# 64-dim attention heads of a two-layer adaLN transformer, two at a time on halves of the TensorE array

## The chip, the core and the metric

The kernel runs on one core of a Trainium2 chip. The metric is the device time of one execution in microseconds. The program runs 32 batch elements through the whole network; the weights are loaded once at the start.

## The reference, cut to what matters

Each batch element has 256 tokens of 128 features in fp32. It passes four blocks: A (causal attention, 8 heads of 64), B (two layers of local attention with 8 heads of 64, window 64, and a GEGLU part), C (attention with 16 heads of 8, not causal) and D (a gated part with weights and activations rounded to fp4 in blocks of 16). The change touches the attention of A and of both layers of B alone, which per head is

```
scores = q @ k.T                      # 256 x 256, K = 64
scores = where(mask, -big, scores)    # A: causal; B: window of 64 and the one before
attn   = softmax(scores) @ v          # 256 x 64
```

The mask is causal in all three, so the kernel computes scores of query tokens 0 to 127 against keys 0 to 127 (128 columns), and of query tokens 128 to 255 against keys 0 to 255 (256 columns): 384 columns per head.

## The kernel before, in words

Two lanes, `L` = 0 and 1, each take every second batch element; there are 16 turns of work, most of them in one loop. Each lane has its own tiles in SBUF and its own four PSUM banks of 512 fp32 columns. Every engine runs the instructions of both lanes in one fixed order: per lane the order is a list of steps (`sequence`, `turnover`), and `TURNS` says for each engine how many steps of lane 0, then of lane 1, then of lane 0 and so on follow each other. Lane 0 is a section ahead of lane 1 (`LEAD`). Semaphores order the engines: `filled` and `taken` count the uses of each bank (`is_filled`, `is_taken`, `is_free`; `bank_uses` lists which use has which bank).

An attention core of 8 heads (`core`) is three parts per head, in the order of `core`: scores of head h, turn (transpose) of the probabilities of head h - 2, values of head h - 3.

- Scores (L707, L708): TensorE adds the mask to the bank with a bf16 product of an identity and the mask, then q times k in fp32, once for the first 128 query tokens (128 columns) and once for the others (256 columns). q of two heads lies on the 128 partitions of `qT`, head 0 of the two on partitions 0 to 63. `kT` has a copy of its own for each half with zeros on the other half's partitions, so that a product over all 128 partitions gives one head's scores. An fp32 product shows in the trace as two MATMULs, each with its LDWEIGHTS. Scores use banks 0 and 1 in turn.
- VectorE takes two negated row maxima (L1079, L1081), ScalarE the exponentials with their sums (L912), VectorE the reciprocals of the sums (L1087), GpSimd scales the probabilities (L658, L660).
- Turn (L720): TensorE transposes three 128x128 blocks into bank 2, ScalarE copies them to `probsT` (L929).
- Values (L742, L744): v (64 columns stationary) times the transposed probabilities, 256 and 128 columns, into partitions 0 to 63 of bank 3 for even heads, 64 to 127 for odd ones. Four heads fill a bank, which VectorE copies to `oT` (`oT` lies in the tile `qk_sin`, L1098). L828 is the output projection that reads `oT`.

The keys come to `kT` by VectorE in block A (L1167) and by ScalarE in block B (L984), each in two instructions, one per half of the partitions.

Block C's core goes the same way with 16 heads of 8 (L701, L720, L736), with scores of 512 columns.

## Time and profile before

| | |
|---|---|
| Median of three runs | 5110.03 us (5107.34 to 5116.74) |
| Profiled execution, its own time | 5108.55 us |
| Its span, first to last instruction | 5106.7 us |
| TensorE busy (matmul) | 4460.4 us, 87% of the span |
| VectorE, ScalarE, GpSimd busy | 2959.6, 2868.9, 2013.8 us |
| Mean granted clock of TensorE | 0.969 of full |

In the trace a MATMUL's length is its latency: the next one starts before it ends. What one costs is the distance between two starts while TensorE is not waiting. PEld is TensorE's loading of stationary operands, which runs beside the products. The timeline merges instructions of one kind that follow each other in order of their start.

### The profile page before, as it was taken

The numbers are of one execution on the slowest core, as the hardware profiler recorded it, in microseconds if no ns is written. First come the engines' busy times: TensorE is split into PE (matmuls) and PEld (weight loads), VectorE is DVE, ScalarE is ACT, GpSimd is POOL, SyncE is SP. The second block draws the span as 40 slices with busy tenths as digits, with TensorE's granted clock in tenths as the row PEclk, the third lists the DMA queues.
The fourth block names the chain that finished last, engine by engine and source line by source line (L and its number), as shares of the span: only waits on it lengthen the run. The fifth ranks groups of instructions, "written<-read, shape, count | busy, mean of one in ns | idle before, by whom it ended". The sixth has DMA issues, their size and how long they took to land. (4 is left out here: it accounts for less than half of the span.)

```text
span 5106.7 us, 89683 instructions
## 1 busy us (share of the span) xinstructions
PE 4460.4 (87%) x22625; PEld 2931.2 (57%) x22625; DVE 2959.6 (58%) x8661; ACT 2868.9 (56%) x8676; POOL 2013.8 (39%) x3560
## 2 busy tenths in 40 slices
PE   4898898988989888898888989889898898988988
PEld 3565665655556555555656656566565565655555
DVE  4646566564665546566465655646656466565654
ACT  2555555555555555655556556556555555555554
POOL 1343433434343442434434334343343434334343
PEclk9999999999999999999999999999999999999999
DMA  2000000000000000000000000000000000000000
GB/s 67 1 2 5 1 5 2 2 5 1 6 1 2 5 1 6 1 4 3 1 6 1 5 2 1 6 1 5 2 2 5 1 5 2 2 5 1 3 1 3
DMA packets 29214, 22.90 MB, mean 4 GB/s; under 512 B 5906, under 2 KB 27772, under 8 KB 28668
## 3 DMA queue, kind: packets, MB, share of 16 engines
q1 hardware_dynamic: 28668, 16.39, 1.1%
q8 instruction: 249, 4.08, 0.3%
q14 instruction: 297, 2.43, 0.2%
HBM read 12.19 MB, written 4.19 MB: 3 GB/s over the span
## 5 line engine op out<-in xcount | busy, mean ns | idle before, releaser
L658 POOL TENSOR_TENSOR probs<-probs,rz 128x128 f32<-128x128 f32 (+1 forms) x1280 | 646.8, 505 | 2257.0 <-DVE rz L1087 2254.4
L912 ACT ACTIVATE probs<-bank,negmax 128x256 f32<-128x256 f32 (+1 forms) x2560 | 1107.8, 441 | 748.4 <-DVE negmax L1076 408.9
L929 ACT ACTIVATE probsT<-bank 128x384 f32<-128x384 f32 (+1 forms) x1280 | 675.8, 534 | 327.4 <-PE bank L720 326.7
L708 PE MATMUL bank<-kT,qT 128*128 128x128 f32 (+1 forms) x3072 | 747.6, 342 | 0.0
L720 PE MATMUL bank<-ident,probs 128*128 128x128 f32 x4352 | 684.4, 277 | 64.3 <-POOL probs L660 34.4
L720 PEld LDWEIGHTS bank<-ident,probs 128*128 128x128 f32 x4352 | 511.0, 141 | 299.9 <-POOL probs L660 122.4
L1076 DVE TENSOR_REDUCE negmax<-bank 128x2 f32<-128x512 f32 x512 | 350.1, 689 | 489.7 <-PE bank L701 487.4
L660 POOL TENSOR_SCALAR probs<-probs,rz 128x256 f32<-128x256 f32 x1280 | 630.2, 492 | 0.0
L701 PE MATMUL bank<-k_heads,q_c 128*128 128x256 f32 x2048 | 557.7, 396 | 47.7 <-POOL k_heads L645 45.3
L625 POOL TENSOR_TENSOR qk_cos<-qk_cos,qk_sin 128x512 f32<-128x512 f32 x256 | 325.0, 1270 | 594.5 <-DVE qk_sin L1207 594.5
L1079 DVE TENSOR_REDUCE negmax<-bank 128x1 f32<-128x128 f32 x768 | 222.1, 289 | 575.0 <-PE bank L708 570.7
L912 ACT ACTIVATION_READ_ACCUMULATOR probs<-bank,negmax 128x1 f32 x2560 | 516.8, 202 | 0.0
L708 PEld LDWEIGHTS bank<-kT,qT 128*128 128x128 f32 x3072 | 469.7, 193 | 33.2 <-issue 5.0
L736 PE MATMUL bank<-probsT,v_c 128*32 128x256 f32 x2048 | 481.1, 385 | 0.0
L768 PE MATMUL bank<-wqkv_b,shifted 128*128 128x512 f32 x768 | 415.7, 659 | 55.5 <-DVE shifted L1188 53.1
L701 PEld LDWEIGHTS bank<-k_heads,q_c 128*128 128x128 f32 x2048 | 350.8, 190 | 190.0 <-issue 105.8
L742 PE MATMUL bank<-probsT,v_ab 128*64 128x256 f32 x1536 | 455.6, 404 | 1.1
L707 PE MATMUL bank<-mask_bf,ident_bf 128*128 128x128 bf16 (+1 forms) x1536 | 382.7, 249 | 67.9 <-ACT kT L984 48.5
L1081 DVE TENSOR_REDUCE negmax<-bank 128x1 f32<-128x256 f32 x768 | 317.7, 414 | 0.0
L736 PEld LDWEIGHTS bank<-probsT,v_c 128*32 128x32 f32 x2048 | 169.9, 109 | 185.8 <-issue 77.3
L1098 DVE COPY qk_sin<-bank 128x512 f32<-128x512 f32 (+1 forms) x224 | 145.9, 652 | 219.6 <-PE bank L744 145.5
L744 PE MATMUL bank<-probsT,v_ab 128*64 128x128 f32 x1536 | 270.2, 273 | 0.0
(150 smaller groups left out, 6801.1 us busy)
## 6 DMA issues: line engine op xcount, KB each, us to landing
x_in<-in_x SPq DMA_DIRECT2D x32, 128.0 KB, 2.3
out_x<-x_out SPq DMA_DIRECT2D x32, 128.0 KB, 1.8
wqkv_b<-in_wqkv_b SPq DMA_DIRECT2D x1, 1536.0 KB
wqkv_a<-in_wqkv_a SPq DMA_DIRECT2D x1, 768.0 KB
qk_cos<-in_wmod SPq DMA_DIRECT2D x2, 384.0 KB
w<-in_w SPq DMA_DIRECT2D x1, 682.0 KB
wo_b<-in_wo_b SPq DMA_DIRECT2D x1, 512.0 KB
xpos<-in_c_xpos SPq DMA_DIRECT2D x2, 256.0 KB
```

What stands on the lines that cost most here:

```text
L658: g_.tensor_tensor(probs[L][:, b, 0:n], probs[L][:, b, 0:n], rz[L][:, b, 0:1].broadcast_to([P, n]), ALU.mult)
L660: g_.tensor_scalar(probs[L][:, b, n:end], probs[L][:, b, n:end], rz[L][:, b, 1:2], 1.0, ALU.mult, ALU.mult).then_inc(s_probs[L], 1)
L701: last = mm(s[:, t * T:(t + 1) * T], q_c[L][:, 0, t * P:(t + 1) * P], k_heads[L][:, h, :], start=True, stop=True)
L707: mm(s[:, cols], ident_bf[:], mask_bf[:, 0 if core == "A" else 1, cols], start=True, stop=False)
L708: last = mm(s[:, cols], qT[L][:, c, t * P:(t + 1) * P], kT[L][:, c, h % 2, 0:(t + 1) * P], start=False, stop=True)
L720: last = tp(ps(L, f"P{g}")[:, n * P:(n + 1) * P], probs[L][:, g % 3, col:col + P], ident[:])
L736: last = mm(acc[rows, 0:T], v_c[L][:, s, h // 4, CPAD * (h % 4):CPAD * (h % 4 + 1)], pt[:, s * T:(s + 1) * T], start=(h % 4 == 0 and s == ...
L742: mm(acc[rows, col:col + T], v_ab[L][:, 0, h, :], pt[:, 0:T], start=True, stop=False, skip_group_check=True)
L768: mm(ps(L, name)[:, 0:w.shape[-1]], src[:, t * P:(t + 1) * P], w, start=True, stop=True).then_inc(sem_filled(L, name), 1)
L912: last = f(probs[L][:, g % 3, start:ends[t]], ps(L, name)[:, start:ends[t]], ACT.Exp, bias=negmax[L][:, g % 2, t:t + 1], accum_out=z[L][:, ...
L929: f(dst, src, func).then_inc(sem_taken(L, name), 1)
L1076: v.tensor_reduce(negmax[L][:, g % 2, :], ps(L, name)[:].rearrange("p (t n) -> p t n", t=NT), AX_X, ALU.max, negate=True).then_inc(s_max[L ...
```

## The change

The heads of A and B are taken in pairs; C is as before.

- A pair's scores are one step. Each of the two heads has a bank; the mask is added with one bf16 product of 384 columns per bank. Then q times k runs over 64 partitions on the half of the array's rows where that head's data lies (`tile_position=(DH * a, 0)`), head 0 and head 1 of the pair in turn. `kT` loses its zeros and its second copy, and the keys are written to it in one instruction instead of two.
- A pair's transposes go to the same two banks that held its scores, after the exponentials have taken them.
- A pair's values go to the last 128 columns of the same two banks: query tokens 0 to 127 to one bank, 128 to 255 to the other, in six products of 128 columns, head 0 on the array's columns 0 to 63, head 1 on 64 to 127, in turn. One VectorE copy per pair takes both banks' outputs.
- Even pairs use banks 0 and 1, odd pairs 2 and 3. The order of a core is now S0 S1 T0 V0 S2 T1 V1 S3 T2 V2 T3 V3 (scores, turn, values). Each engine's `TURNS` are other numbers.
- `probs`, `negmax`, `z` and `rz` have four places (two pairs) in place of two or three; `probsT` has the two heads of one pair.

```diff
+def pair_steps():
+    steps = [("scores", 0), ("scores", 1)]
+    for j in range(PAIRS):
+        steps += [("turn", j), ("values", j)]
+        if j + 2 < PAIRS:
+            steps.append(("scores", j + 2))
+    return steps
...
+    def pair_core(first):
+        for part, j in pair_steps():
+            p = first + j
+            name = {"scores": "S", "turn": "P", "values": "O"}[part]
+            uses.extend((f"{name}{p}.{a}", 2 * (p % 2) + a) for a in range(2))
...
 TURNS = {
...
-            "0 2 1 6 3 1 1 2 2 1 2 1 1 5 6 3 1 1 1 8 9 6 4 5 2 1 1 3 3 1 1 4 3 2 1 4 1 1 1 1 1 1 2 1 2 3 1 4 3 2 "
+            "1 1 4 5 2 6 2 1 1 1 2 1 3 5 1 3 4 2 5 2 2 1 2 2 1 1 2 2 2 1 1 2 1 2 1 4 1 4 1 3 3 1 2 3 5 5 1 4 2 2 "
...
-    kT = per_lane("kT", [P, CHUNKS, 2, T])
+    kT = per_lane("kT", [P, CHUNKS, T])
...
-                c = h // 2
-                for t, cols in ((0, slice(0, P)), (1, slice(P, 3 * P))):
-                    mm(s[:, cols], ident_bf[:], mask_bf[:, 0 if core == "A" else 1, cols], start=True, stop=False)
-                    last = mm(s[:, cols], qT[L][:, c, t * P:(t + 1) * P], kT[L][:, c, h % 2, 0:(t + 1) * P],
-                              start=False, stop=True)
...
-                mm(acc[rows, col:col + T], v_ab[L][:, 0, h, :], pt[:, 0:T], start=True, stop=False,
-                   skip_group_check=True)
-                last = mm(acc[rows, col + P:col + T], v_ab[L][:, 1, h, :], pt[:, T:T + P], start=False, stop=True,
-                          skip_group_check=True)
...
+            for a in range(2):
+                mm(ps(L, f"S{p}.{a}")[:, 0:3 * P], ident_bf[:], mask_bf[:, 0 if core == "A" else 1, :],
+                   start=True, stop=False, skip_group_check=True)
+            for t, cols in ((0, slice(0, P)), (1, slice(P, 3 * P))):
+                for a in range(2):
+                    rows = slice(DH * a, DH * (a + 1))
+                    last = mm(ps(L, f"S{p}.{a}")[:, cols], qT[L][rows, c, t * P:(t + 1) * P],
+                              kT[L][rows, c, 0:(t + 1) * P], start=False, stop=True, tile_position=(DH * a, 0),
+                              skip_group_check=True)
...
+            for n, (t, s) in enumerate(((0, 0), (1, 0), (1, 1))):
+                acc = ps(L, f"O{p}.{t}")
+                for a in range(2):
+                    last = mm(acc[DH * a:DH * (a + 1), 3 * P:4 * P], v_ab[L][:, s, 2 * c + a, :],
+                              probsT[L][:, a, n * P:(n + 1) * P], start=(s == 0), stop=(s == t),
+                              tile_position=(0, DH * a), skip_group_check=True)
...
+                for t in range(NT):
+                    dve.wait_ge(*is_filled(L, i, f"O{p}.{t}"))
+                v.tensor_copy(oT[L][:, p % PAIRS, :].rearrange("p (t n) -> p t n", t=NT),
+                              both[:, :, 3 * P:4 * P]).then_inc(sem_taken(L, f"O{p}.0"), 1)
+                v.engine_nop().then_inc(sem_taken(L, f"O{p}.1"), 1)
```

TensorE's order in the last attention core of a turn, before. `bank0_1` is lane 0's bank 1, ISA is a wait; one head's scores, one head's transposes and one head's values take turns.

```order
L697 ISA
L707 MATMUL bank0_1<-mask_bf,ident_bf 128x128
L708 MATMUL bank0_1<-kT_0,qT_0 128x128
L707 MATMUL bank0_1<-mask_bf,ident_bf 128x256
L708 MATMUL bank0_1<-kT_0,qT_0 128x256
L717 ISA
L718 ISA
L720 MATMUL bank0_2<-ident,probs_0 128x128 x3
L729 ISA
L730 ISA
L742 MATMUL bank0_3<-probsT_0,v_ab_0 64x256
L744 MATMUL bank0_3<-probsT_0,v_ab_0 64x128
```

And in the changed kernel, in the first attention cores of a turn, one of each lane (`banks1_1` is the second pair of lane 1's banks, L755 the mask, L760 the scores, L772 the transposes, L784 the values; "x2" and "x6" are products of the two heads of a pair in turn).

```order
L779 ISA x2
L784 MATMUL banks1_1<-probsT_1,v_ab_1 64x128 x6
L769 ISA
L770 ISA
L772 MATMUL banks0_0<-ident,probs_0 128x128 x3
L769 ISA
L770 ISA
L772 MATMUL banks0_0<-ident,probs_0 128x128 x3
L753 ISA x2
L755 MATMUL banks1_1<-mask_bf,ident_bf 128x384 x2
L760 MATMUL banks1_1<-kT_1,qT_1 128x128 x2
L760 MATMUL banks1_1<-kT_1,qT_1 128x256 x2
```

Two heads' scores are one block of six products in place of eight, two heads' values one block of six in place of four, and the other lane's pair stands between a pair's values and its next scores.

## Rows read from the trace of the kernel before

**Rows 1.** The page, part 1: busy time of each engine.

```profile
PE 4460.4 (87%) x22625; PEld 2931.2 (57%) x22625; DVE 2959.6 (58%) x8661; ACT 2868.9 (56%) x8676; POOL 2013.8 (39%) x3560
```

**Rows 2.** Busy by stretch: us, PE, PEld, DVE, ACT, POOL; clock, DMA share, GB/s.

```profile
1318.10:1354.60 36.50, 32.57 (x172) 21.66 (x171) 27.65 (x86) 19.64 (x63) 7.10 (x17) 1.00 0.02 4
...
1393.90:1435.50 41.60, 30.83 (x112) 17.80 (x109) 28.40 (x74) 17.87 (x38) 13.98 (x14) 0.88 0.01 3
...
1484.10:1500.90 16.80, 12.01 (x50) 8.81 (x49) 10.40 (x29) 9.31 (x19) 5.03 (x4) 0.80 0.00 0
...
1277.00:1591.00 314.00, 278.58 (x1422) 183.34 (x1420) 184.43 (x544) 179.49 (x544) 126.01 (x222) 0.97 0.01 3
```

**Rows 3.** Timeline, TensorE: start us, length us, instructions, count, idle before.

```profile
2004.73 0.23 PE L707 MATMUL bank<-mask_bf,ident_bf 128*128 128x128 bf16 x1 [1.52 <-ACT kT L984]
2004.79 0.44 PE L708 MATMUL bank<-kT,qT 128*128 128x128 f32 x2
2005.07 0.27 PE L707 MATMUL bank<-mask_bf,ident_bf 128*128 128x256 bf16 x1
2005.18 0.60 PE L708 MATMUL bank<-kT,qT 128*128 128x256 f32 x2
2005.61 0.22 PE L707 MATMUL bank<-mask_bf,ident_bf 128*128 128x128 bf16 x1
...
2006.58 0.65 PE L742 MATMUL bank<-probsT,v_ab 128*64 128x256 f32 x2
2007.06 0.38 PE L744 MATMUL bank<-probsT,v_ab 128*64 128x128 f32 x2
2007.38 0.55 PE L720 MATMUL bank<-ident,probs 128*128 128x128 f32 x3
2007.76 0.22 PE L707 MATMUL bank<-mask_bf,ident_bf 128*128 128x128 bf16 x1
...
2010.93 0.54 PE L720 MATMUL bank<-ident,probs 128*128 128x128 f32 x3
2011.40 0.65 PE L742 MATMUL bank<-probsT,v_ab 128*64 128x256 f32 x2
```

**Rows 4.** Timeline, TensorE, two heads' values together, and what follows.

```profile
100.59 0.66 PE L742 MATMUL bank<-probsT,v_ab 128*64 128x256 f32 x4
101.08 0.40 PE L744 MATMUL bank<-probsT,v_ab 128*64 128x128 f32 x4
101.40 0.55 PE L720 MATMUL bank<-ident,probs 128*128 128x128 f32 x3
```

**Rows 5.** Groups by line and shape: busy us, mean ns, idle before.

```profile
L742 PE MATMUL bank<-probsT,v_ab 128*64 128x256 f32 x1536 | 455.6, 404 | 1.1
...
L929 ACT ACTIVATE probsT<-bank 128x384 f32<-128x384 f32 x768 | 375.7, 492 | 218.6 <-PE bank L720 218.1
...
L984 ACT ACTIVATE kT<-bank 64x512 f32<-64x512 f32 x256 | 151.3, 591 | 9.1 <-PE bank L762 4.8
...
L1098 DVE COPY qk_sin<-bank 128x512 f32<-128x512 f32 x192 | 132.4, 689 | 146.1 <-PE bank L744 145.5
...
L1167 DVE TENSOR_TENSOR kT<-bank,pe_k 64x512 f32<-64x512 f32 x128 | 87.6, 684 | 2.2 <-PE bank L775 0.8
```

**Rows 6.** Timeline, VectorE, ScalarE and GpSimd in one softmax.

```profile
2005.81 0.29 DVE L1079 TENSOR_REDUCE negmax<-bank 128x1 f32<-128x128 f32 x1 [3.92 <-PE bank L708]
...
2006.02 0.41 DVE L1081 TENSOR_REDUCE negmax<-bank 128x1 f32<-128x256 f32 x1
...
2006.47 0.37 ACT L912 ACTIVATE probs<-bank,negmax 128x128 f32<-128x128 f32 x1 [1.36 <-DVE negmax L1081]
...
2006.83 0.47 ACT L912 ACTIVATE probs<-bank,negmax 128x256 f32<-128x256 f32 x1
...
2007.67 0.40 POOL L658 TENSOR_TENSOR probs<-probs,rz 128x128 f32<-128x128 f32 x1 [4.23 <-DVE rz L1087]
...
2008.04 0.48 POOL L660 TENSOR_SCALAR probs<-probs,rz 128x256 f32<-128x256 f32 x1
```

More of the change, by code:

```diff
@@ L136, in phases, with core @@
     return [(i, phase) for phase_list in lists for phase in phase_list]
-def core(i, name, heads):
-    return [(i, ("core", name, part, h)) for h in range(heads + 3) for part in ("scores", "turn", "values")]
+def core(i, name):
+    if name == "C":
+        return [(i, ("core", name, part, h)) for h in range(CHEADS + 3) for part in ("scores", "turn", "values")]
+    return [(i, ("pair", name, part, j)) for part, j in pair_steps()]
 def turnover(i, missing=None):
@@ L394, in build @@
     hT_q = thirds(beside_heads(4 * NT * FF, 3 * T))
-    bank = [[ctx.enter_context(nc.psum_tensor(f"bank{L}_{b}", [P, 512], F32)) for b in range(4)]
-            for L in range(LANES)]
+    two_banks = [[ctx.enter_context(nc.psum_tensor(f"banks{L}_{s}", [P, 2, 512], F32)) for s in range(2)]
+                 for L in range(LANES)]
+    bank = [[two_banks[L][b // 2][:, b % 2, :] for b in range(4)] for L in range(LANES)]
     loaded = sem("loaded")
@@ L568, in run @@
                     core_step(L, i, *args)
+                elif kind == "pair":
+                    name, part, j = args
+                    pair_step(L, i, name, part, FIRST_PAIR[name] + j)
                 else:
@@ L746, in weighted_values @@
-            if h % group == group - 1:
+            rows = slice(CPAD * (h // 4), CPAD * (h // 4 + 1))
+            for s in range(NT):
+                last = mm(acc[rows, 0:T], v_c[L][:, s, h // 4, CPAD * (h % 4):CPAD * (h % 4 + 1)],
+                          pt[:, s * T:(s + 1) * T], start=(h % 4 == 0 and s == 0),
+                          stop=(h % 4 == 3 and s == NT - 1), tile_position=(0, CPAD * (h // 4)))
+            if h == CHEADS - 1:
                 last.then_inc(sem_filled(L, name), 1)
@@ L749, in core_step @@
         def core_step(L, i, core, part, h):
-            first, heads = CORES[core]
-            if part == "scores" and h < heads:
-                scores(L, i, core, first, h)
-            elif part == "turn" and 2 <= h <= heads + 1:
-                turn_probs(L, i, core, first + h - 2)
-            elif part == "values" and h >= 3:
-                weighted_values(L, i, core, first, h - 3)
+            if part == "scores" and h < CHEADS:
+                scores_c(L, i, h)
+            elif part == "turn" and 2 <= h <= CHEADS + 1:
+                turn_probs_c(L, i, FIRST_C + h - 2)
+            elif part == "values" and h >= 3:
+                weighted_values_c(L, i, h - 3)
@@ L758, in turned, with pair_step @@
+        def pair_step(L, i, core, part, p):
+            if part == "scores":
+                pair_scores(L, i, core, p)
+            elif part == "turn":
+                pair_turn(L, i, p)
+            else:
+                pair_values(L, i, p)
         def turned(L, i, name, pieces):
@@ L825, in phase_step @@
                 pe.wait_ge(*is_free(L, i, f"{tag}.out"))
[L826 removed]
+                for t in range(NT):
+                    pe.wait_ge(*is_taken(L, i, f"O{FIRST_PAIR[tag] + PAIRS - 1}.{t}"))
                 for c in range(CHUNKS):
@@ L977, in phase_step @@
                 src = ps(L, name)[:].rearrange("p (c n) -> p c n", c=CHUNKS)
-                if u < 2:
-                    take(L, i, name, qT[L][:, :, cols], src)
-                else:
-                    act.wait_ge(*is_filled(L, i, name))
-                    for half in range(2):
-                        rows = slice(DH * half, DH * (half + 1))
-                        last = f(kT[L][rows, :, half, cols], src[rows], ACT.Copy)
-                    last.then_inc(sem_taken(L, name), 1)
+                take(L, i, name, (qT if u < 2 else kT)[L][:, :, cols], src)
             elif phase == "gate":
@@ L1164, in phase_step @@
                 else:
-                    for half in range(2):
-                        rows = slice(DH * half, DH * (half + 1))
-                        last = v.tensor_tensor(kT[L][rows, c:c + 2, half, :], src[rows],
-                                               pe_k[rows].unsqueeze(1).broadcast_to([DH, 2, T]), ALU.add)
+                    last = v.tensor_tensor(kT[L][:, c:c + 2, :], src, pe_k[:].unsqueeze(1).broadcast_to([P, 2, T]),
+                                           ALU.add)
                 last.then_inc(sem_taken(L, name), 1)
```

266 lines of the change are left out of this document (141 added, 125 removed), and 61 rows, old and new, of the table TURNS.

## The prediction

> **What bounds the kernel now.** I read the page first, then the busy time by stretch, then TensorE's timeline in an attention core, then the groups by shape. TensorE is busy for 4460.4 us of the 5106.7 us span, no other engine for more than 2960 us [rows 1]. One turn of the loop is 314.0 us with TensorE busy for 278.6 [rows 2]. Two stretches of it, with both lanes outside the cores, have TensorE busy for 30.8 of 41.6 us and 12.0 of 16.8; the other 255.6 us hold 278.6 - 42.8 = 235.7 us, 92%. All cores lie in these dense stretches. What stands in front of TensorE there moves the end; the sparse stretches wait for chains of small work and the change doesn't touch them.
>
> **Scores and values before.** The distance between starts is the cost. A head's scores run from 2004.73 to 2005.61, 0.88 us: mask 0.06, two passes of 128 columns 0.28, mask 0.11, two passes of 256 columns 0.43 [rows 3]. So an fp32 pass of 256 columns costs 0.215 us, and one of 128 columns 0.11 where its load is hidden (0.28 is 2 x 0.11 and 0.06 for a load that isn't). A head's values: 2006.58 to 2007.06 is 0.48, two passes of 256 (0.43) and 0.05 of load; 2007.06 to 2007.38 is 0.32, two passes of 128 (0.22) and 0.10 that I read as leaving the half array. Entering it costs too: from three transposes to the values are 0.47 us (2010.93 to 2011.40), from three transposes to a full-array product 0.38 (2007.38 to 2007.76), so 0.09 [rows 3]. Values are 0.80 + 0.09 = 0.89 us a head. A pair costs 2 x 0.88 + 2 x 0.89 = 3.54 us.
>
> Some heads share the array already. In the order, each head's L742 is followed by its L744; at 100.59 four L742 passes start one after the other, 0.66 us from first start to last end [rows 4], where two take 0.65 [rows 3], and four L744 follow. An even and an odd head, on different column halves, ran together, and both took 100.59 to 101.40, 0.81 us: the price of one. How many do so: 768 heads at 0.65 us would keep L742 busy for 499 us, it is 455.6 [rows 5], so about 43/0.65 = 67 meetings, worth 67 x 0.88 = 59 us that the kernel already has.
>
> **Scores and values after.** Masks: two of 384 columns at 0.11 per 256, 0.33. Scores: 0.09 to enter the row halves, 0.06 of load, 2 x 0.11 + 2 x 0.215 = 0.65 for the passes of one head with the other's beside them, 0.10 to leave, 0.01 offset: 1.24 us. Values: 0.09, 0.05, six passes of 128 columns 0.65, 0.10, 0.01: 0.91 us (0.90 summed). The transposes stay at 0.38 a head. Sum: 3.54 - 1.24 - 0.91 = 1.39 us a pair, x 384 pairs (12 per batch element, 32 elements) = 534 us, less the 59 us: 475 us of TensorE time, 29.7 us a turn.
>
> No row shows two row halves at once. Bounds for the scores: nothing beside each other, 1.24 + 0.65 = 1.89 us a pair, and fully so, 1.24. I take the latter: the nearest, the values at 100.59 [rows 4], has no visible tax on the second head, and here the two heads even write to different banks. For the values the order of the pair (head 0, head 1, head 0, ...) is what the same rows show to be free. The one unknown is how fast the instructions come: 12 products in 0.65 us. There eight took 0.81, 0.10 each; if that were issue and not the columns, values would be 1.2 us and 384 x 0.3 = 115 us of the gain gone. The columns alone explain it (0.48 + 0.32), so I take 0.91. Four changes of array mode per pair stand against four before, so they cancel.
>
> **The other engines.** ScalarE writes the keys of B with half of 256 instructions at 591 ns: -76 us. VectorE writes those of A with half of 128 at 684 ns: -44 us; its output copies go from 192 of 689 ns to 384 of about half the columns, which I put at 0.4 us: 154 - 132 = +22 us [rows 5]. TensorE, busy for 92% of the dense stretches, hides all of it, so it counts as nothing; where that cover is gone it is worth at most the 98 us that it sums to.
>
> **The chain.** A core becomes more of a chain: a bank pair holds scores, transposes and outputs, so scores of pair p + 2 wait until the outputs of pair p are copied, and a lane has two pairs in flight. Behind that wait on TensorE stand the other lane's steps too, since its order is fixed. From the rows, unloaded: scores until readable 1.3; maxima 0.6 for the first head; exponentials 2 x 0.9 (2006.47 to 2007.30 and handing over); 0.37 to GpSimd (2007.30 to 2007.67); 0.85 scaling of the second head [rows 6]; its transposes 0.55 [rows 3]; copy 0.49 [rows 5]; values 0.9; output copy 0.4 and handing over: 7.3 to 7.7 us. Two in flight give one pair in 3.8 us. TensorE needs 1.24 + 0.76 + 0.91 = 2.9 us for it, ScalarE 4 x 0.44 (the two exponentials of each head, with the read of the sum) + 2 x 0.49 = 2.7. So a lane alone in a core takes 4 x 3.8 + 2 = 17 us where it took about 8 x 2.15 + 3.5 = 20.7: 3.5 us better, of TensorE's 29.7/6 = 5 us per core. Where the other lane has dense work (its own core or C's) the whole 5 us count. There are six cores in a turn; the stretch at 1318.1, one lane's core beside the other's fp4 work, has VectorE busy for 27.7 of 36.5 us [rows 2], and there I expect little. Three at 5 us and three at 2.3 us make 22 us.
>
> **The clock.** The granted clock is 1.00 of its 2.4 GHz level in the stretch with a core, and on average 0.88 and 0.80 in the two where TensorE waits most, so part of these ran at 1.2 GHz [rows 2]. With more idle time between the cores' products more of a turn may run so. I charge 2 us a turn. Left: 20 us a turn, x 16 = 320 us, two thirds of the 475.
>
> Sum: 5108.55 - 320 = 4789 for the profiled execution. The median of the runs is 1.5 us above it: 4790 us.
>
> **Rivals.**
> 1. Row halves take turns (13%). For it: no row shows them together. Against: column halves do. Pair gain 3.54 - 1.89 - 0.91 = 0.74, x 384 - 59 = 225 us, two thirds kept: 4958 us.
> 2. Passes start strictly in program order (8%). A head's second pass waits for its first, so only a second pass and the next head's first are side by side: values seven slots of 0.11 in place of six, scores 0.11 + 0.11 + 3 x 0.215 = 0.87 in place of 0.65. 384 x 0.33 = 127 us less: 348, two thirds 232: 4877 us. Against it: four L742 start ahead of the first L744 [rows 4]. The Trainium skill (TensorE: Matmul & The Clock Gate, Part 3) has products start and end in program order, whatever tile they are on; by that rule it would be this case, and the trace does not agree for column halves.
> 3. All of the TensorE time comes off (14%): the new order puts dense work of the other lane beside every core. 5110 - 475 = 4635 us.
> 4. Slower (9%): the chain under load. It has some eleven hand-overs; if the other lane's work makes each wait 0.8 us more, it is 7.5 + 8.8 = 16.3 us, and a core of two such rounds 33 to 35 us. Above some 14 us per round the cores set the time. Now the engines' order lets eight single heads flow with three in flight, at 2.15 us each. With 3 us more for each of three cores of a lane a turn grows by 9 us: 5110 + 144 = 5254 us. Against it: TensorE, where the queueing would be, has less in it, and the other engines are below 60%.
> 5. The gain is eaten by idle time (4%): same time within 0.2%, 5110 us.
>
> **Chances and range.** My forecast has 52%. The range of 4600 to 4980 us takes in rivals 1 to 3, the issue bound (115 us, two thirds: 4867) and leaves out 4 and 5. The forecast's own range is 4700 to 4880. A change under 0.2% (10 us) can't be told from none here. Faster by more than 0.2%: 86%; within: 4%; slower: 10%.
>
> **What the changed profile would show.** Values of a pair: twelve passes of L784 in about 0.75 us from first to last start, scores L760 about 0.7 us for eight; if L760 takes 1.3 us it is rival 1, if about 0.9 rival 2. TensorE busy near 4000 us, a turn of about 294 us. If single-lane cores take over 25 us, the chain was priced too low; more idle time before L772 or L784 on ScalarE or GpSimd would say where. A mean clock below 0.93 would say that the clock cost more than 2 us a turn. I am wrong in kind if the turn is not shorter while L760 and L784 have these lengths.

## The result: 1.7% slower

The changed kernel takes 5198.22 us (median of four runs, 5195.02 to 5204.47) against 5111.98 us for the kernel before beside it. The ratio is 1.0167, with a 95% interval of 1.0155 to 1.0179. The forecast was 4790 us, with a range of 4600 to 4980: it is wrong in sign, and 408 us off.

The page of the changed kernel, part 1, the answer to [rows 1]:

```profile
PE 4189.2 (81%) x23393; PEld 2648.5 (51%) x23393; DVE 2907.7 (56%) x8787; ACT 2783.2 (54%) x8548; POOL 1988.2 (38%) x3560
```

TensorE is busy for 271 us less than the 4460.4 before, in a span of 5197.1 us that is 90 us longer: its time without work went from 646 to 1008 us. One turn of the loop (the counterpart of the last line of [rows 2]), and the mean granted clock:

```profile
1337.40:1654.80 317.40, 259.29 (x1462) 164.22 (x1460) 180.32 (x546) 173.63 (x536) 124.13 (x222) 0.95 0.01 3
...
core 0: 5197.1 us, clock 0.942
```

A turn takes 317.4 us with TensorE busy for 259.3, where 294 was forecast and the turn of before took 314.0. Over all the turns the difference is a little larger: from one lane's second input to its sixteenth, 14 turns, the kernels take 4379.0 us before and 4440.7 after, so 62 of the 90 us lie there and the rest in the start and the end. The clock has two levels, 1.2 and 2.4 GHz, so a mean of 0.942 means some 2 x 0.058 x 5197 = 603 us at 1.2 GHz, where 0.969 of before meant 317 us (the clock's own records add up to 607 and 316).

The timeline of TensorE in the changed kernel, two lanes in their cores side by side, against [rows 3] and [rows 4]:

```profile
1411.57 0.50 PE L755 MATMUL banks<-mask_bf,ident_bf 128*128 128x384 bf16 x2
1412.00 0.93 PE L760 MATMUL banks<-kT,qT 64*128 64x128 f32 x8
1412.86 0.88 PE L772 MATMUL banks<-ident,probs 128*128 128x128 f32 x6
1414.86 0.88 PE L784 MATMUL banks<-probsT,v_ab 128*64 128x128 f32 x12 [1.13 <-ACT probsT L979]
1415.66 0.88 PE L772 MATMUL banks<-ident,probs 128*128 128x128 f32 x6
1416.38 0.49 PE L755 MATMUL banks<-mask_bf,ident_bf 128*128 128x384 bf16 x2
1416.80 0.93 PE L760 MATMUL banks<-kT,qT 64*128 64x128 f32 x8
1417.65 0.88 PE L784 MATMUL banks<-probsT,v_ab 128*64 128x128 f32 x12
1419.38 0.50 PE L755 MATMUL banks<-mask_bf,ident_bf 128*128 128x384 bf16 x2 [0.85 <-DVEq L1149]
```

Masks and scores of a pair go from 1411.57 to 1412.86: 1.29 us (1.24 forecast), where one head took 0.88. Values go from 1414.86 to 1415.66: 0.80, and with the 0.09 us to enter that [rows 3] gave, 0.89 (0.91 forecast): the values of two heads take what those of one took. What the forecast did not have is in the brackets: TensorE waits 1.13 us for ScalarE's copy of the transposes, and 0.85 us for the outputs' copy, with both lanes in their cores.

Whom VectorE waits for in the changed kernel (us, times, longest), and the same view of before:

```profile
DVE qk_sin L1147 <- PE banks L784: 491.0, 259, 5.5
DVE negmax L1136 <- PE banks L760: 400.1, 285, 3.9
```

```profile
DVE qk_sin L1098 <- PE bank L744: 145.5, 97, 3.0
DVE negmax L1079 <- PE bank L708: 570.7, 487, 4.7
```

VectorE now stands 491 us at the copy of the outputs (L1147, L1098 before), 345 us more, while its wait for the scores fell by 171. An engine that waits in order holds up what is queued behind the waiting instruction. Behind this one stand the maxima of the pair after next, and behind them the reciprocals (L1143) of the *next* pair, which need nothing of either. VectorE's timeline in the changed kernel, same place:

```profile
1414.03 0.22 DVE L1143 RECIPROCAL rz<-z 128x2 f32<-128x2 f32 x2
1415.78 0.42 DVE L1147 COPY qk_sin<-banks 128x256 f32<-128x256 f32 x1 [1.54 <-PE banks L784]
1417.76 0.29 DVE L1136 TENSOR_REDUCE negmax<-banks 128x1 f32<-128x128 f32 x1 [1.55 <-PE banks L760]
...
1419.16 0.22 DVE L1143 RECIPROCAL rz<-z 128x2 f32<-128x2 f32 x2
```

Taken over all heads of the 64-dim cores (last exponential's sum read to the start of its reciprocal): 1.4 us in one lane and 1.8 in the other before, 4.7 and 5.5 us in the changed kernel; for the middle two of a core's four pairs 6.5 to 8.9 us. The diff shows why, once one asks for it: in `pair_steps` a lane's order is turn j, values j, scores j + 2, turn j + 1, and VectorE's reciprocals are in the turn step.

### The profile page after: what moved, and what is told of

Read it like the earlier page. It is cut to its first block and busy times, and to the rows that moved or that the text cites. A ratio compares the mean times of both kernels' runs of the same rounds, so it can differ in the third digit from the quotient of the medians.

```text
span 5197.1 us, 91919 instructions
## 1 busy us (share of the span) xinstructions
PE 4189.2 (81%) x23393; PEld 2648.5 (51%) x23393; DVE 2907.7 (56%) x8787; ACT 2783.2 (54%) x8548; POOL 1988.2 (38%) x3560
## 5 line engine op out<-in xcount | busy, mean ns | idle before, releaser
L979 ACT ACTIVATE probsT<-banks 128x384 f32<-128x384 f32 (+1 forms) x1280 | 654.3, 538 | 301.2 <-PE banks L772 203.8
L952 ACT ACTIVATE probs<-banks,negmax 128x256 f32<-128x256 f32 x1024 | 475.9, 472 | 480.8 <-DVE negmax L1118 474.0
L969 ACT ACTIVATE probs<-banks,negmax 128x128 f32<-128x128 f32 (+1 forms) x1536 | 625.1, 429 | 198.3 <-DVE negmax L1137 196.1
L711 PE MATMUL banks<-k_heads,q_c 128*128 128x256 f32 x2048 | 550.7, 393 | 27.5 <-POOL k_heads L652 15.9
L732 PE MATMUL banks<-probsT,v_c 128*32 128x256 f32 x2048 | 532.9, 385 | 0.0
L808 PE MATMUL banks<-wqkv_b,shifted 128*128 128x512 f32 x768 | 440.9, 712 | 74.1 <-DVE shifted L1226 72.5
L711 PEld LDWEIGHTS banks<-k_heads,q_c 128*128 128x128 f32 x2048 | 356.3, 189 | 172.7 <-issue 89.1
L1147 DVE COPY qk_sin<-banks 128x256 f32<-128x256 f32 x384 | 162.4, 423 | 494.1 <-PE banks L784 491.0
L772 PE MATMUL banks<-ident,probs 128*128 128x128 f32 x2304 | 384.7, 295 | 65.6 <-POOL probs L675 65.1
L784 PE MATMUL banks<-probsT,v_ab 128*64 128x128 f32 x4608 | 357.2, 295 | 96.9 <-ACT probsT L979 96.9
L784 PEld LDWEIGHTS banks<-probsT,v_ab 128*64 128x64 f32 x4608 | 262.6, 144 | 199.6 <-ACT probsT L979 151.9
L760 PE MATMUL banks<-kT,qT 64*128 64x128 f32 (+1 forms) x3072 | 363.0, 356 | 0.0
L772 PEld LDWEIGHTS banks<-ident,probs 128*128 128x128 f32 x2304 | 259.7, 146 | 200.0 <-POOL probs L675 142.0
L719 PE MATMUL banks<-ident,probs 128*128 128x128 f32 x2048 | 317.1, 277 | 26.7 <-POOL probs L664 25.7
```

What stands on the lines that cost most here:

```text
L711: last = mm(s[:, t * T:(t + 1) * T], q_c[L][:, 0, t * P:(t + 1) * P], k_heads[L][:, h, :], start=True, stop=True)
L732: last = mm(acc[rows, 0:T], v_c[L][:, s, h // 4, CPAD * (h % 4):CPAD * (h % 4 + 1)], pt[:, s * T:(s + 1) * T], start=(h % 4 == 0 and s == ...
L760: last = mm(ps(L, f"S{p}.{a}")[:, cols], qT[L][rows, c, t * P:(t + 1) * P], kT[L][rows, c, 0:(t + 1) * P], start=False, stop=True, tile_po ...
L772: last = tp(ps(L, name)[:, n * P:(n + 1) * P], pair_probs[L][:, 2 * (p % 2) + a, n * P:(n + 1) * P], ident[:])
L784: last = mm(acc[DH * a:DH * (a + 1), 3 * P:4 * P], v_ab[L][:, s, 2 * c + a, :], probsT[L][:, a, n * P:(n + 1) * P], start=(s == 0), stop=( ...
L808: mm(ps(L, name)[:, 0:w.shape[-1]], src[:, t * P:(t + 1) * P], w, start=True, stop=True).then_inc(sem_filled(L, name), 1)
```

## The experiments

Three figures are used throughout. Time at 1.2 GHz comes from the clock's records. TensorE's work is its busy time less half of that part of it that lay at 1.2 GHz, that is, what it would be at 2.4 GHz throughout. Idle is span less busy. Busy times hold the modelled ends of products, so differences of work are good to some tens of us. The medians are of all runs, the other columns of the profiled one. "New order" is a table of turns from a search, described at e12.

| kernel | median us | clock | TensorE busy | of it at 1.2 GHz | work at 2.4 GHz | idle |
|---|---|---|---|---|---|---|
| before | 5112 | 0.969 | 4460 | 266 | 4327 | 646 |
| after | 5198 | 0.942 | 4189 | 522 | 3928 | 1008 |
| before, new order | 5024 | 0.988 | 4444 | 95 | 4397 | 580 |
| after, new order | 5205 | 0.932 | 4241 | 606 | 3938 | 962 |
| after, reciprocals ahead, new order | 5004 | 0.939 | 4188 | 538 | 3919 | 823 |
| halves in old steps, new order | 4934 | 0.953 | 4135 | 409 | 3930 | 784 |
| the same, longer search | 4881 | 0.955 | 4100 | 395 | 3902 | 769 |
| score halves alone, new order | 5141 | 0.959 | 4352 | 348 | 4178 | 787 |

So the change did take 4327 - 3928 = 399 us of work from TensorE. 362 us came back as idle time and 128 us as clock (261 lost against 133): -399 + 362 + 128 = +91 us.

### Is it TensorE's time, or the chain?

`e1_after_no_mask`, the changed kernel:

```
-            for a in range(2):
-                mm(ps(L, f"S{p}.{a}")[:, 0:3 * P], ident_bf[:], mask_bf[:, 0 if core == "A" else 1, :],
-                   start=True, stop=False, skip_group_check=True)
```

> The changed kernel without the products that write the mask into the pair cores' banks (768 products of 384 columns are left out, so keys above the diagonal are not masked). A mask product costs about 0.17 us of TensorE, so 384 pairs x 0.34 us = about 130 us of TensorE's time goes. Theory (the changed kernel waits for the pair's chain and for what its written order puts next, TensorE's time no longer decides): most of it turns into waits, 0 to 45 us come off the 5198. Rival (TensorE's busy time still decides, the forecast's gain was eaten by something that costs TensorE time, such as the clock): 110 to 150 us come off.

(The scores' products then carry `start=True`, so they open the bank in the mask's place.) Measured: 5236.37 us (5226.61 to 5244.55), 38 us *slower* than the changed kernel, clock 0.909, 955 us at 1.2 GHz. Neither case: 184 us of work went, 61 us came back as idle time and 161 us as clock.

`e2_after_no_scaling`: GpSimd's two instructions per head work on one column each.

> The changed kernel with GpSimd's scaling of the pair cores' probabilities cut to one column for each of the two instructions (the rows are not normalised). A head's scaling goes from about 0.41 + 0.49 us to about 0.2, so a pair's chain is shorter by about 1.4 us and nothing changes on TensorE, ScalarE or VectorE. Theory (the chain of a pair decides in the cores): with two pairs in flight 0.7 us a pair, 24 pairs a turn in two lanes that run side by side, so 8 us a turn, about 100 to 130 us off the whole. Rival (TensorE's time or the order decides): under 30 us off.

Measured: 5197.42 us, no change: the rival's case. By the three figures idle time fell by 36 us, work by 30, and the clock (0.931) took 64. Shortening one link of the chain did not help; that alone did not clear the chain, as the runs below show, and why the clock took just as much stays open.

`e3_before_no_mask` and `e4_before_no_scaling`: the same two edits in the kernel before.

> The kernel before without its 1536 mask products (keys above the diagonal are not masked). Its TensorE loses about the same 130 us or a little more. If the forecast's reading of the kernel before was right (TensorE sets the time), 100 to 150 us come off its 5112. If the kernel before was already bound by chains and by the written order, under 50 us.

> The kernel before with GpSimd's scaling of the 64-dim cores' probabilities cut to one column each (the rows are not normalised). If TensorE sets the time, under 25 us come off; if chains do, 60 us or more. Compared with the same cut in the changed kernel it tells whether the pair's chain became decisive with the change: theory says the changed kernel gains at least twice as much.

Measured: 5059.47 us for the first, 51 us off the median (37 off the profiled span) for some 116 us of work, with idle +26 and clock +54. This lies beside the case of chains and order (under 50 us) and far from that of TensorE (100 to 150): less than half of a saving in work came off the time, in a kernel whose order and chain were not touched. The second took 5091.24 us, 19 us off. That is the case of TensorE (under 25 us), and it goes against the theory that the changed kernel would gain at least twice as much: e2 gained nothing there. So the two edits don't point to one bound. What they show is that neither shorter scaling nor less TensorE work comes off the time in full, before or after.

### The clock

`e5_after_mask_twice`: the mask products are issued twice, `for n in range(4)` over `S{p}.{n % 2}`.

> The changed kernel with every mask product of the pair cores issued twice (the second writes the same values over the first, the results stay as they are): 768 products more, about 0.17 us each at 2.4 GHz, 131 us of TensorE work added. Theory now (the time that TensorE is freed of is partly given back by its clock, since it spends more of the span at 1.2 GHz when it has less to do: leaving the mask out took 183 us of work away and brought the clock from 0.942 to 0.909): the clock rises to 0.95 to 0.97, and the time changes by between -30 and +40 us. Rival (the clock has nothing to do with it, the work adds up): +100 to +140 us, clock unchanged.

Measured: 5352.75 us, 154 us more, clock 0.928: the theory fell, and the rival's unchanged clock did too. 117 us of work came on top, 53 us of clock with them, and only 15 us of idle time went. Work put ahead of the scores, inside a pair's own row, fills no wait and brings no clock. Together with e1, which lost by taking the same work away, it says that the clock does not follow the amount of work alone.

`e8_after_fill_norm_waits`:

```
                 k, = args
+                pe.wait_ge(*is_free(L, i, f"feat{k}"))
+                for _ in range(6):
+                    mm(ps(L, f"feat{k}")[:, 0:3 * P], ident_bf[:], mask_bf[:, 0, :], start=True, stop=True)
                 pe.wait_ge(s_normed[L], i * N_LN + k + 1)
```

> The changed kernel with six mask products more (0.17 us each, about 1 us) ahead of TensorE's wait for the normed tokens at L802, into the bank that this step fills anyway; there are 192 such steps, and 159 of them wait 1.5 us on the average. Results stay as they are. Theory of the clock: the work falls mostly into waits, so the time at 1.2 GHz falls by 60 us or more (clock 0.95 to 0.96) and the time by 0 to 40 us. Rival: the clock stays and the time grows by 30 to 190 us.

Measured: 5204.82 us (5197.49 to 5208.31), within 0.2% of the changed kernel; clock 0.952. 178 us of work came in, 131 us of idle time and 37 us of clock loss went. The theory has the clock right (105 us less at 1.2 GHz) and not the gain of 0 to 40 us: work laid into waits does raise the clock, but what it gave back here only paid for the rest of itself. The clock does not explain the loss by itself: where it stood higher, the time stayed.

### One lane alone

`e6_after_one_lane` and `e7_before_one_lane`: `if L: continue` in the loop that hands out the steps, on every engine.

> The changed kernel with lane 1's steps left out on every engine (half of the batch is not computed): what one item needs by its own chain of steps, with no other lane in its way. Theory (the pair's steps, two heads each, make a lane's chain longer than the steps of one head did): 15 to 25 us a turn longer than the kernel before cut in the same way, though TensorE has 30 us less work over both lanes: 4300 to 4800 us. Rival (the lane's chain became shorter with the work): 5 to 15 us a turn shorter than the kernel before.

> The kernel before with lane 1's steps left out. Theory: 4000 to 4500 us, shorter than the changed kernel cut in the same way by 200 to 400 us. Rival: longer than it by 80 to 240 us. In both: if one lane alone takes more than about 85% of the time of two, two lanes can hide little more of each other and taking work from TensorE alone can't give much.

Measured: 4596.61 us after, 3958.6 before. The changed kernel's lane takes 638 us longer by itself, at a clock of 0.690 against 0.834; alone it needs 88% of the time of two lanes, where the kernel before needs 77%. That is the theory's side, but at 40 us a turn about twice its size. A core, from its first mask to its last values, takes 21.0 to 21.8 us before and 32.4 to 34.2 us after (medians of a turn's three cores), where the forecast had 20.7 and 17. TensorE in the kernel before, one lane, steady state:

```profile
568.01 0.65 PE L744 MATMUL bank<-probsT,v_ab 128*64 128x256 f32 x2
568.49 0.38 PE L746 MATMUL bank<-probsT,v_ab 128*64 128x128 f32 x2
568.81 0.23 PE L709 MATMUL bank<-mask_bf,ident_bf 128*128 128x128 bf16 x1
568.87 0.44 PE L710 MATMUL bank<-kT,qT 128*128 128x128 f32 x2
569.15 0.27 PE L709 MATMUL bank<-mask_bf,ident_bf 128*128 128x256 bf16 x1
569.26 0.60 PE L710 MATMUL bank<-kT,qT 128*128 128x256 f32 x2
569.88 0.54 PE L722 MATMUL bank<-ident,probs 128*128 128x128 f32 x3
570.35 0.65 PE L744 MATMUL bank<-probsT,v_ab 128*64 128x256 f32 x2
```

No brackets: a head every 2.34 us here, and TensorE doesn't wait. The changed kernel, one lane, from the transposes of pair 0 to the values of pair 1, four engines:

```profile
708.88 0.51 ACT L971 ACTIVATE probs<-banks,negmax 128x256 f32<-128x256 f32 x1
...
709.00 0.55 PE L774 MATMUL banks<-ident,probs 128*128 128x128 f32 x3 [2.24 <-POOL probs L677]
709.24 0.24 ACT L971 ACTIVATION_READ_ACCUMULATOR probs<-banks,negmax 128x1 f32 x1
...
709.82 0.90 PE L774 MATMUL banks<-ident,probs 128*128 128x128 f32 x3 [0.27 <-POOL probs L677]
710.75 0.49 ACT L981 ACTIVATE probsT<-banks 128x384 f32<-128x384 f32 x1 [0.68 <-PE banks L774]
711.29 1.55 PE L786 MATMUL banks<-probsT,v_ab 128*64 128x128 f32 x12 [0.58 <-ACT probsT L981]
712.89 0.42 DVE L1149 COPY qk_sin<-banks 128x256 f32<-128x256 f32 x1 [4.82 <-PE banks L786]
713.46 0.82 PE L757 MATMUL banks<-mask_bf,ident_bf 128*128 128x384 bf16 x2 [0.61 <-DVEq L1151]
714.21 1.65 PE L762 MATMUL banks<-kT,qT 64*128 64x128 f32 x8
715.89 0.29 DVE L1138 TENSOR_REDUCE negmax<-banks 128x1 f32<-128x128 f32 x1 [2.58 <-PE banks L762]
...
716.96 0.22 DVE L1145 RECIPROCAL rz<-z 128x2 f32<-128x2 f32 x2
717.20 0.40 POOL L676 TENSOR_TENSOR probs<-probs,rz 128x128 f32<-128x128 f32 x1 [7.43 <-DVE rz L1145]
...
718.11 1.72 PE L774 MATMUL banks<-ident,probs 128*128 128x128 f32 x6 [2.25 <-POOL probs L677]
...
720.41 1.55 PE L786 MATMUL banks<-probsT,v_ab 128*64 128x128 f32 x12 [0.58 <-ACT probsT L981]
```

Pair 1's exponentials end at 709.5. Its reciprocals start at 716.96, because VectorE first waits 4.82 us for pair 0's values and 2.58 us for pair 2's scores. GpSimd waits 7.43 us for them and TensorE 2.25 us for GpSimd. Two pairs are in the banks, but one is in flight: values start at 711.29 and again 9.1 us later, at 720.41 (and 5.4 us apart for the last two pairs of a core, where no scores stand between). The clock is low here too: TensorE waited 2.24 us until 709.00, its records have the clock fall at 709.71, and the eight passes of L762 take 1.65 us where they take 0.93 at 2.4 GHz.

`e9_recip_ahead` and, with lane 1 left out, `e10_recip_ahead_one_lane`. On VectorE only (`reciprocals` holds the four lines that go):

```
             elif part == "turn":
-                for a in range(2):
-                    b = 2 * (p % 2) + a
-                    dve.wait_ge(*is_taken(L, i, f"S{p}.{a}"))
-                    v.reciprocal(rz[L][:, b, :], z[L][:, b, :]).then_inc(s_rz[L], 1)
+                if p % PAIRS == 0:
+                    reciprocals(L, i, p)
             else:
+                if p % PAIRS < PAIRS - 1:
+                    reciprocals(L, i, p + 1)
                 for t in range(NT):
                     dve.wait_ge(*is_filled(L, i, f"O{p}.{t}"))
```

> The changed kernel with one edit in VectorE's code: the reciprocals of pair j + 1 are written ahead of the copy of pair j's outputs, no longer behind it and behind the maxima of pair j + 2. In the changed kernel cut to one lane the exponentials of pair 1 end at 709.5 and their reciprocals start at 716.96, behind L1149 and L1138, so a lane has in fact one pair in flight, 9.1 us each, where the forecast had two at 3.8. Theory: with both lanes this lies inside the cores too; but the written orders of the four engines were made for the old places, so only part comes back: 40 to 150 us off the 5198. Rival (the cores' chain is hidden by the other lane's work, TensorE's order decides): within 20 us of 5198.

> The same edit in the changed kernel with lane 1's steps left out. Theory: a core of four pairs takes 22 to 27 us where it takes 34 us now, three cores a turn, 16 turns, and the clock recovers with it: 4597 falls to 3950 to 4250 us. Rival (the bank chain scores, transposes, outputs in the same two banks is what holds a pair, the reciprocals' place adds nothing): 4500 us or more.

Measured: 5143.47 us with both lanes (ratio to before 1.0061, 1.0040 to 1.0082), so 55 of the 86 us come back from moving two instructions, 0.22 us together, ahead of one copy and the maxima behind it, with the table of turns untouched; the mean delay of a reciprocal falls to 2.2 and 2.1 us. With one lane 4272.4 us, 324 us less, cores 27.2 to 29.0 us, a little above what was expected. In this run TensorE with one lane:

```profile
668.69 1.55 PE L786 MATMUL banks<-probsT,v_ab 128*64 128x128 f32 x12 [0.58 <-ACT probsT L981]
670.85 0.82 PE L757 MATMUL banks<-mask_bf,ident_bf 128*128 128x384 bf16 x2 [0.61 <-DVEq L1157]
671.60 1.65 PE L762 MATMUL banks<-kT,qT 64*128 64x128 f32 x8
673.19 1.54 PE L774 MATMUL banks<-ident,probs 128*128 128x128 f32 x6
676.48 0.88 PE L786 MATMUL banks<-probsT,v_ab 128*64 128x128 f32 x12 [1.76 <-ACT probsT L981]
```

L774 at 673.19 has no wait any more. What is left of the cycle, 7.8 us from values to values, is the second thing the forecast missed: in the order of the lane TensorE's work stands in a row with two copies in it, 0.61 us of waiting for the outputs' and 1.76 for the transposes'. The first comes of the shared bank pair, since the scores of pair j + 2 need the banks that pair j's outputs leave; the second of the order, in which the values of a pair stand right behind its transposes.

`e11_steps_and_recip_one_lane`: `turn j + 1` written ahead of `scores j + 2` on every engine, so that the scores lie between a pair's transposes and its values. On VectorE only the reciprocals of pair 1 stand ahead; those of pairs 2 and 3 are in the turn step again.

> The changed kernel with lane 1's steps left out, the reciprocals ahead for pair 1, and the steps of a lane's core in another order on every engine: the transposes of pair j + 1 stand ahead of the scores of pair j + 2, so that ScalarE's copy of the transposes lies beside the scores. Theory: a core takes 19 to 24 us; 100 to 250 us less than with the reciprocals' move alone. Rival (the chain through the banks stays the same, so the order on TensorE gives nothing): within 60 us of the run with the reciprocals' move alone.

Measured: 4252.1 us, 20 us less, cores 25.8 to 27.6 us: the rival's number. It does not show that the banks hold the lane, though. TensorE's wait for the transposes' copies (L786, here L787) fell from 228.4 to 56.3 us, while its wait for GpSimd's scaling (L774, here L775) rose from 120.8 to 337.5: one wait went for another, and GpSimd stands behind the reciprocals that are back in their late place. What this order gives with all the reciprocals ahead was not run.

### The written order

`e12_after_new_order` and `e13_before_new_order`: only the numbers of `TURNS` differ.

> The changed kernel with only its table of turns written anew: by a search of my own that knows the program's semaphores, the durations of its instructions as its trace shows them, and that TensorE runs at half clock when it had little to do. Nothing else differs. It shares its method with the next run, the kernel before, so the two together say how much of the loss belongs to the order that the changed kernel was given and how much to its steps. Theory (the loss lies in the steps: reciprocals behind the next pair's scores, one pair in flight): no order mends that, 0 to 130 us off 5198, and it stays slower than the kernel before with an order of the same method. Rival (the order is the cause): 200 us or more off, and faster than the kernel before with a new order.

> The kernel before with its table of turns written anew by the same search. Theory: 0 to 110 us off its 5112, and it stays at least 60 us faster than the changed kernel with a new order. Rival: less gain than the changed kernel's, which passes it.

Measured: 5205.1 us after (ratio to before 1.0182, 1.0163 to 1.0201), nothing gained; 5024.12 us before (0.9825, 0.9808 to 0.9841), 1.7% gained. A new order does not mend the changed kernel: the reciprocals' mean delay in it is still 4.4 and 5.4 us. The loss is not in the order that the changed kernel was given, as far as this search can tell. How much a search leaves lying is itself some 50 us, as e16 shows, so smaller differences between kernels with new orders are not safe.

`e14_recip_ahead_new_order`: the edit of e9, and new turns.

> The changed kernel with the reciprocals of pair j + 1 ahead of the copy of pair j's outputs, and the table of turns written anew by the same search. Theory (with the reciprocals in place two pairs really are in flight, and the TensorE time that the halves save can come off): 4850 to 5000 us, faster than the kernel before and than the kernel before with a new order. Rival (the chain through the two banks still holds the cores): 5050 us or more, no faster than the kernel before with a new order.

Measured: 5003.89 us (0.9781, 0.9765 to 0.9797). Against e12 the reciprocals' place is now worth 201 us: once two pairs can be in flight, an order can use it. Against e13 only 20 us are left for 478 us less of work, less than a search can leave lying. That is between the two cases: 4 us outside the theory's range. The reciprocals' mean delay is 1.2 and 1.8 us here, as before the change, so what is left is not theirs.

`e15_halves_in_old_steps`: the kernel before, TensorE's part; `names` are the score banks of heads h and h + 1, and `weighted_values` writes both heads' values on column halves into bank 3. The keys are written as in the changed kernel, and the table of turns is new:

```
-    probsT = per_lane("probsT", [P, 2, 2 * T])
+    probsT = per_lane("probsT", [P, 3, 2 * T])
...
         def scores(L, i, core, first, h):
+            if core != "C" and h % 2:
+                return
...
+            for name in names:
+                mm(ps(L, name)[:, 0:3 * P], ident_bf[:], mask_bf[:, 0 if core == "A" else 1, :],
+                   start=True, stop=False, skip_group_check=True)
+            for t, cols in ((0, slice(0, P)), (1, slice(P, 3 * P))):
+                for a, name in enumerate(names):
...
+            elif part == "values" and core != "C" and h >= 4 and h % 2 == 0:
+                weighted_values(L, i, core, first, h - 4)
```

> The two halves of the array in the kernel before's own steps: a head still has its steps of its own on VectorE, ScalarE and GpSimd, scores use banks 0 and 1, transposes bank 2, outputs of four heads bank 3; only TensorE writes the scores of heads 2j and 2j + 1 together on row halves at the even step, and their values together on column halves at a later even step (a third buffer for the transposed probabilities). Keys are written as in the changed kernel. Table of turns written anew. Theory (the halves' saving is real, 1.2 to 1.4 us of TensorE a pair, and is kept where no bank pair and no late reciprocal holds the chain): 4800 to 4950 us, the fastest so far. Rival (less work only lowers the granted clock and adds idle time): within 60 us of the kernel before with a new order.

Measured: 4934.16 us (0.9655, 0.9637 to 0.9673), 90 us faster than the kernel before with a new order. Its TensorE with both lanes in their cores:

```profile
1044.27 0.65 PE L754 MATMUL bank<-probsT,v_ab 128*64 128x256 f32 x4
1044.75 0.39 PE L758 MATMUL bank<-probsT,v_ab 128*64 128x128 f32 x4
1044.97 0.60 PE L754 MATMUL bank<-probsT,v_ab 128*64 128x256 f32 x4
1045.40 0.39 PE L758 MATMUL bank<-probsT,v_ab 128*64 128x128 f32 x4
1045.72 0.55 PE L729 MATMUL bank<-ident,probs 128*128 128x128 f32 x3
1046.10 0.49 PE L710 MATMUL bank<-mask_bf,ident_bf 128*128 128x384 bf16 x2
1046.52 0.93 PE L715 MATMUL bank<-kT,qT 64*128 64x128 f32 x8
1047.38 0.87 PE L729 MATMUL bank<-ident,probs 128*128 128x128 f32 x6
```

Masks and scores take 1.28 us here (1046.10 to 1047.38) and the values of a pair 0.70 and 0.75 (1044.27 to 1044.97 to 1045.72), about the prices of the changed kernel, and there are no waits in these rows. In the table e13 against e15 is the forecast's sum made visible: work 4397 - 3930 = 467 us less, clock 205 - 48 = 157 us back, idle 784 - 580 = 204 us back, 106 us off the span.

`e16_halves_in_old_steps_2`: another table of turns, nothing else.

> The halves of the array in the kernel before's own steps, as in the run that took 4934 us, with the table of turns from a longer search. The order is the only difference. Theory (order and chain share what is left, TensorE has 784 us without work in that run): 4860 to 4930 us. Rival (the search has nothing more to give on the chip, its model's errors are larger than its gain): 4930 to 4970 us.

Measured: 4880.75 us (0.9544, 0.9519 to 0.9570): 4.6% faster than the kernel before and the fastest here. It is within the theory's range, so part of what the halves save was still held by the order. The kernel before did not get the longer search, so e15, and not this run, is what compares with e13.

`e17_score_halves_alone`: e15 with the values as before, new turns.

> One part of the change alone: the kernel before's steps with the scores of heads 2j and 2j + 1 written together on row halves at the even step (keys in the changed kernel's form), and the values one head at a time as before; the table of turns written anew by the same search. The scores' share of the halves is about 0.5 us a pair, 192 us of TensorE. Its price is that the scores of a pair need both score banks free at once, where one head needs one. Theory (what counts is where the chain stands): little or nothing against the kernel before with a new order, 4990 to 5080 us. Rival (TensorE's time comes off wherever it is saved): 4870 to 4950 us.

Measured: 5140.9 us (1.0045, 1.0031 to 1.0059), worse than either case: 117 us slower than the kernel before with a new order, with 219 us less of work, 207 us more of idle time and 126 more of clock. Which of the ties costs it was not taken apart, and part of it can be the search; one tie that shows is that TensorE waits for ScalarE at the scores, since a pair needs both banks. The view of waits of this kernel:

```profile
PE bank L704 <- ACT probs L915: 86.4, 80, 2.7
```

In the kernel before that wait is 13.2 us, with a new order 21.2, and in e15 55.1. With the values' halves added, which is e15, 248 us more of work go and no idle time comes back. The values' halves alone were not run.

## Why the prediction was wrong

**Right: the halves.** A pair's scores take 1.29 us (1.24 said) and its values 0.89 (0.91 said). TensorE's work fell by 399 us after against before (475 said). e15 against e13 has 467, but that is no hit: the 475 are net of 59 us for heads that happen to meet in the order of before, and in e13's order fewer do (the 256-column products of the values are busy for 484.3 us there, 455.6 before), which by the same sum leaves some 20 of the 59 and makes it 514. Both are some 50 to 80 us short, which the prices of a pair don't explain and which is near what the busy times can tell. Rivals 1 and 2 are out: L760's eight passes take 0.55 us from first to last start, and with 0.215 for the last pass 0.76, where taking turns needed 1.3 and strict program order 0.87 and a load of 0.06. (The 0.93 of the timeline holds the latency of the last pass, and read against the forecast's "about 0.9" it would have pointed to rival 2.) The second head's pass starts 6 to 7 ns behind the first's, on row halves as on column halves. The Trainium skill (TensorE: Matmul & The Clock Gate, Part 3) has such tiles start some 4 ns apart, and the trace agrees in kind, at 6 to 7 ns. The same part has products start and end in program order, which is the rule of rival 2, and the trace does not agree.

**Wrong: "Two in flight give one pair in 3.8 us".** This is the step that turned the sign. The sum of 7.3 to 7.7 us for a pair's chain was made from links that follow each other by their data. That the next pair's links could run beside them was assumed from the banks. It was never checked against the order in which each engine issues them: `pair_steps` puts values j and scores j + 2 between scores j + 1 and turn j + 1, and on VectorE the turn step is the reciprocal. A lane alone took 9.1 us a pair, and a core 32 to 34 us, not 17. Moved, the reciprocals alone are worth 55 of the 86 us in the order given, where the kernel stays 0.6% slower than before, and 201 us with new orders, where it becomes 2.2% faster.

**Wrong: the rest of the same step.** With the reciprocals in place a lane alone still takes 7.8 us a pair, with about half of its time at 1.2 GHz (clock 0.739). TensorE's waits for the two copies lie in the lane's own row. How much of this the shared bank pair costs is open. e14 and e15 have the same work to 11 us, and differ by 70 us in the median (by 39 us of idle time and 64 of clock in the profiled runs). But they also differ in how many heads a step holds, and one search against another moved e15's kernel by 53 us.

**Wrong: 22 us a turn kept, then 2 for the clock.** Even in e15, without the late reciprocals and the shared banks, 106 us of 467 came off the span, not two thirds. The forecast read 92% busy in the dense stretches as a bound by TensorE; e3 shows the kernel before giving back 51 us for 116. It also took the stretches outside the cores as untouched. They are not: TensorE's wait for the normed tokens is its largest, and went from 91.3 us to 242.1. That is a matter of the written order and not of the shorter work: with a new order and the same pair steps (e12, the last line) it is 71.7 us. But e12 is no faster for it: TensorE's wait for GpSimd's scaling at the transposes went from 65.1 to 112.6 us there, and the clock took 42 us more.

```profile
PE bank L762 <- DVE normed L1150: 91.3, 138, 3.1
```

```profile
PE banks L802 <- DVE normed L1190: 242.1, 159, 3.2
PE banks L784 <- ACT probsT L979: 96.9, 133, 1.5
```

```profile
PE banks L809 <- DVE normed L1197: 71.7, 67, 2.9
```

The clock took 128 us (8 us a turn) in the changed kernel and 157 in e15, where 32 were charged. The sign that was named for this, a mean clock below 0.93, was set too low: at 0.942 it had already cost four times the charge.

**Rival 4 named the right place at the wrong price.** It had cores of 33 to 35 us from hand-overs delayed by load, and 5254 us, at 9%. One lane's cores are that long without any load. The doubt stood in the text ("over 25 us: the chain was priced too low"); the check that would have decided it, writing down VectorE's steps in order for one lane, needed only the diff.

**The other engines** were counted right in sign: ScalarE is 86 us less busy (76 said), VectorE 52 (22 said, as 44 less and 22 more). No run tells whether any of it comes off the time.

## What to carry over

When a change merges steps, write out for each engine, for one lane, what it issues in order, and look for an instruction that stands behind a wait it doesn't need; a chain summed by its data says only how long one item takes, never how many are in flight. Run (or trace on paper) one lane alone: where it takes nearly as long as two (88% here), expect that work saved on the busiest engine comes back as idle time. And put a saving on one engine in without touching the others' steps first: the same halves gave +1.7% in merged steps (+1.8% with a new order) and -3.5% in the old steps with a new order, of which the order alone was -1.7%; a longer search made it -4.6%.

## What the runs showed of the hardware

- TensorE's clock acts as a tax on waits. From before to after the time at 1.2 GHz rose from 316 to 607 us with TensorE's idle time (646 to 1008 us), and in one lane alone the changed kernel ran 2850 of 4597 us at it. The Trainium skill (TensorE: Matmul & The Clock Gate, Part 1) tells of a kernel in which the wait between bursts of products brings the lower clock every time. The trace agrees that it comes again and again, in 131 stretches after against 59 before, though not at every wait.
- Less work can be slower: leaving out 768 mask products made the changed kernel 38 us slower (clock 0.942 to 0.909).
- 1152 extra products ahead of waits (e8) cost 7 us, within what can be measured: the time at 1.2 GHz fell from 607 to 502 us with them.
- No issue limit showed on the halves: twelve passes of 128 columns take 0.80 us from their first start to the next instruction, with 6 to 7 ns between the two halves and 109 ns between a half's passes (160 behind the first).
